# Centred feed-forward weights, separate sums of probabilities and a new opening in a fused transformer block

### What does this kernel compute?

```python
def layernorm(x, eps=1e-05):
    return (x - mean(x)) / sqrt(var(x) + eps)

def ffn(x):
    w = simulate_quantize_int4(kernel)          # 128 x 128
    return x @ w + bias + (x @ a) @ b           # rank 16

def attn(x):
    q = einsum('bld,dhk->blhk', x, Wq)
    latent = einsum('bld,dc->blc', x, Wkv_down)
    k = einsum('blc,chk->blhk', latent, Wk_up)
    v = einsum('blc,chk->blhk', latent, Wv_up)
    s = einsum('bqhd,bkhd->bhqk', q, k) / sqrt(64)
    p = softmax(where(causal, s, neg_inf))
    return einsum('bqhd,hdo->bqo', einsum('bhqk,bkhd->bqhd', p, v), Wout)

x = x + 0.5 * ffn(layernorm(x))
x = x + attn(layernorm(x))
x = x + 0.5 * ffn(layernorm(x))
```

### Which lines change?

- Both feed-forward norms move behind their matmul. The weights are multiplied once by (identity - 1/128), which takes the mean out; the raw input is transposed and multiplied, and VectorE multiplies the product by the inverse deviation while it adds the residual, in four operations of 128 columns in place of one of 512. The normalisations of `x_in` and `x2` on ScalarE and the shifts for them go.
- Sums of probabilities get buffers of their own (`totals`). Three additions of a group, over four heads each, replace six over two heads. The row sums of the first key blocks are taken from `first_probs` in `weigh_latents`; the others stay in `weigh_ones`.
- The selecting ones shrink to one strip that is read at shifted places (`row_ones`).
- The opening: the front makes the keys before the queries, the attention weights are transposed after the first feed-forward product, their copies go to ScalarE, values and output weights are combined in round -1, the keys' DMAs go out ahead of the queries', and rounds -2 and -1 have lists of their own. Batch 0 takes the first half's maxima to their transpose after one unit of the second half (before: four).
- All other places in the lists are set anew. `BUSY`, the number of filler matmuls of the closing, stays.

```diff
-A_DELAY = 4
-A_ORDER = ([(0, u) for u in HALF_UNITS] + [(1, u) for u in HALF_UNITS[:A_DELAY]] + [(0, None)]
-           + [(1, u) for u in HALF_UNITS[A_DELAY:]] + [(1, None)])
-A_UNITS = len(A_ORDER)
-MAX_T = [A_ORDER.index((half, None)) for half in range(2)]
-LAST_OF_HALF = [max(v for v, (of, u) in enumerate(A_ORDER) if of == half and u) for half in range(2)]
...
+def max_order(delay):
+
+    return ([(0, u) for u in HALF_UNITS] + [(1, u) for u in HALF_UNITS[:delay]] + [(0, None)]
+            + [(1, u) for u in HALF_UNITS[delay:]] + [(1, None)])
+
+
+MAX_ORDER, FIRST_MAX_ORDER = max_order(4), max_order(1)
...
+KEYS_UNIT, QUERY_UNIT = 3, 4
+LATENT_UNIT = QUERY_UNIT + G
...
-FIRST_NORM_AT = [40, 40, 40, 40]
-TAIL_NORM_AT = [32, 32, 32, 32]
...
-ADD_AT = [[13, 20, 20, 20, 20, 21], [29, 32, 32, 32, 32, 32], [38, 39, 44, 45, 45, 48], [48, 48, 49, 49, 54, 54]]
...
+ADD_AT = [[7, 9, 19], [27, 30, 30], [41, 41, 44], [45, 46, 48]]
...
+OPENING_FRONT_AT = [0, 5, 12, 14, 15, 19, 31, 33, 40]
+OPENING_FRONT_ACT_AT = [2, 6, 18, 29, 30, 31, 32, 36, 43]
+OPENING_NORM_AT = [9, 9, 9, 17]
+OPENING_VALUES_AT = 6
+OPENING_KEEP_AT = 6
+OPENING_SUM_AT = 0
+OPENING_STATS_AT = 4
+OPENING_LOW_AT = [13, 15, 16, 20, 31, 36]
+OPENING_NEXT_STATS_AT = 38
+OPENING_FIRST_RSTD_AT = 39
+OPENING_RSTD_AT = 37
+OPENING_BIAS_AT = 3
+
+LAST_ADD_AT = [[19, 19, 22], [24, 24, 24], [30, 30, 32], [32, 41, 41]]
 BUSY = [1, 6, 9, 1]
 WIDE_FROM = GROUP_SCORES
-ADDED = [1, 2, 3]
-GROUP_ADDS = PARTS * len(ADDED)
+GROUP_ADDS = TT - 1
...
-        group_ones = sb("group_ones", [P, G * TT, LD])
+        row_ones = sb("row_ones", [P, G * TT + LD])
...
+        totals = [sb(f"totals{i}", [P, HG, L - P]) for i in range(2)]
+        ffn_in, b_in = totals[1][:, 0, 0:D], totals[1][0:RANK, 1, 0:D]
...
+                if top and t < 0:
+                    place_max(0)
+                if is_first(t):
+                    sp.wait_ge(f_free, KEYS_UNIT + 1)
+                    place_keys(sp, par)
                 if prep:
                     stack_queries(0)
-                if top:
+                if attend and top:
...
+            nc.gpsimd.tensor_scalar(centering[:], identity[:], -1.0 / D, None, ALU.add).then_inc(const_made, 1)
+            pool.wait_ge(const_made, 6)
...
-                def add_probs(off, g, j, part):
-
-                    turn = PARTS * ADDED.index(j) + part
-                    wait_batch(pool, pv_done, t, off, STEPS, g * TT + 1)
+                def add_probs(off, g, j):
+
                     wait_batch(pool, exp_done, t, off, SCORES, scores_by(g * TT + j))
-                    if j != ADDED[0]:
-                        wait_batch(pool, added, t, off, G * GROUP_ADDS, g * GROUP_ADDS + turn - PARTS + 1)
-                    heads = slice(part * HG // PARTS, (part + 1) * HG // PARTS)
-                    total = first_probs[g % 2][:, heads, j * P:L]
-                    nc.gpsimd.tensor_tensor(total, total, probs_of(g, j)[:, heads], ALU.add).then_inc(added, 1)
+                    if j == 1:
+                        wait_batch(pool, den_done, t, off, G, g - 1)
+                    else:
+                        wait_batch(pool, added, t, off, G * GROUP_ADDS, g * GROUP_ADDS + j - 1)
+                    total = totals[g % 2][:, :, (j - 1) * P:]
+                    nc.gpsimd.tensor_tensor(total, first_probs[g % 2][:, :, P:] if j == 1 else total, probs_of(g, j)[:],
+                                            ALU.add).then_inc(added, 1)
...
+            pe.wait_ge(w_dve, 3)
+            pe.wait_ge(const_made, 6)
+            nc.tensor.matmul(score1[:, 0:D], centering[:], quant[:, 1], start=True, stop=True).then_inc(w_pe, 1)
+
+            def transpose_weights():
+
+                pe.wait_ge(w_loaded, 2 * DMA)
+                for j in range(H // 2):
+                    nc.tensor.transpose(ring[j // 4][:, (j % 4) * P:(j % 4 + 1) * P], wq_in[:, j * P:(j + 1) * P], identity[:])
+                    last = nc.tensor.transpose(ring[2][:, j * LD:(j + 1) * LD], wk_in[:, j * P:(j + 1) * P], identity[0:LD, 0:LD])
+                last.then_inc(w_pe, 1)
...
+                def row_sums(off, g, i, of, start, stop):
+
+                    row = G * TT - 1 - g * TT - i
+                    for e in range(HG):
+                        last = nc.tensor.matmul(den_bank[e * LD:(e + 1) * LD, 0:P], row_ones[:, row:row + LD],
+                                                of[:, e, :], start=start, stop=stop)
+                    return last
+
                 def weigh_latents(off, g, j):
 
                     wait_batch(pe, exp_done, t, off, SCORES, scores_by(g * TT + j))
                     if g == 0 and j == 0:
                         wait_batch(pe, lat_landed, t, off, DMA, DMA)
+                        wait_batch(pe, den_free, t, off, 1, 0)
+                        if t + off == 0:
+                            pe.wait_ge(ones_made, 1)
                     if j == 0:
+                        row_sums(off, g, 0, first_probs[g % 2][:, :, 0:P], start=(g == 0), stop=False)
                         wait_batch(pe, y_free, t, off, G, g)
                     for e in range(HG):
                         last = nc.tensor.matmul(y_bank[e * LD:(e + 1) * LD, j * P:L], lat[(par + off) % 2][:, j, :],
@@ -817,23 +871,17 @@
 
                 def weigh_ones(off, g):
 
-                    if g == 0:
-                        wait_batch(pe, den_free, t, off, 1, 0)
-                        if t + off == 0:
-                            pe.wait_ge(ones_made, G * TT)
                     if t == B:
                         stay_busy_by_columns(BUSY[0])
                     wait_batch(pe, added, t, off, G * GROUP_ADDS, (g + 1) * GROUP_ADDS)
-                    for i in range(TT):
...
                     if u in (0, 2):
-                        wait_batch(pe, f_normed, t, 2, 2, 1 + u // 2)
+                        if u == 0:
+                            wait_batch(pe, x_loaded[par], t, 2, *nth(par))
                         for i in range(TT):
-                            last = nc.tensor.transpose(bank[:, i * P:(i + 1) * P], xn[:, i, :], identity[:])
+                            if u == 2:
+                                wait_batch(pe, f_normed, t, 2, TT, i + 1)
+                            of = xn[:, i, :] if u else x_in[:, par, i, :]
+                            last = nc.tensor.transpose(bank[:, i * P:(i + 1) * P], of, identity[:])
                     elif u == 1:
                         for i in range(TT):
-                            last = nc.tensor.matmul(bank[:, i * D:(i + 1) * D], xn_t[:, i * P:(i + 1) * P], w_ffn[:],
+                            last = nc.tensor.matmul(bank[:, i * D:(i + 1) * D], x_t[:, i * P:(i + 1) * P], w_ffn[:],
                                                     start=True, stop=True)
-                    elif u < 8:
-                        if u < 7:
-                            out = bank[:]
-                            high, low = (w[:, 2 * (u - 3):2 * (u - 2)].rearrange("p j e c -> p (j e c)")
+                    elif u < LATENT_UNIT:
...
-                        wait_batch(pe, t_normed, t, -1, 1, 1)
                         for i in range(TT):
-                            last = nc.tensor.transpose(aux[:, i * P:(i + 1) * P], xn3[:, i, :], identity[:])
+                            last = nc.tensor.transpose(aux[:, i * P:(i + 1) * P], x2[:, i, :], identity[:])
                     else:
                         for i in range(TT):
-                            last = nc.tensor.matmul(aux[:, i * D:(i + 1) * D], xn3_t[:, i * P:(i + 1) * P], w_ffn[:],
+                            last = nc.tensor.matmul(aux[:, i * D:(i + 1) * D], x2_t[:, i * P:(i + 1) * P], w_ffn[:],
...
-            link(nc.vector.tensor_tensor(quant[:, 1], score0[:, 0:D], quant[:, 0], ALU.add))
-            nc.vector.tensor_scalar(w_ffn[:], quant[:, 1], 0.5, None, ALU.mult).then_inc(w_dve, 1)
+            nc.vector.tensor_tensor(quant[:, 1], score0[:, 0:D], quant[:, 0], ALU.add).then_inc(w_dve, 1)
             dve.wait_ge(w_pe, 3)
-            for i in range(2):
-                nc.vector.tensor_copy(wq_t[:, i * 4:(i + 1) * 4, :].rearrange("p j d -> p (j d)"), ring[i][:])
-            nc.vector.tensor_copy(wk_t[:].rearrange("p j c -> p (j c)"), ring[2][:, 0:H // 2 * LD]).then_inc(w_dve, 1)
+            nc.vector.tensor_scalar(w_ffn[:], score1[:, 0:D], 0.5, None, ALU.mult).then_inc(w_dve, 1)
...
+                    if prep and u == sum_at:
                         wait_batch(dve, f_full, t, 2, F_UNITS, 2)
                         wait_batch(dve, xb_made, t, 2, 1, 1)
                         wait_batch(dve, x1_saved[par], t, 0, *nth(par))
-                        nc.vector.tensor_tensor(x1[:, par].rearrange("p i d -> p (i d)"), aux[:],
-                                                xb[:].rearrange("p i d -> p (i d)"), ALU.add).then_inc(f_free, 1)
+                        wait_batch(dve, f_rstd_made, t, 2, 2, 1)
+                        for i in range(TT):
```

(63 more changed lines are left out.)

343 lines of the change are left out of this document (159 added, 184 removed).

### What does the profiler show before the change?

The page is one execution under the profiler, slowest core; times in us unless marked ns, Lnnn a source line. Parts: engine busy times, 40 slices in busy tenths (PEclk is TensorE's granted clock), DMA queues, the critical chain, the costliest instruction groups (busy, mean ns, idle before and its releaser), DMA issues. The chain is left out here.

```text
span 810.2 us, 21032 instructions
## 1 busy us (share of the span) xinstructions
PE 776.1 (96%) x7518; PEld 587.6 (73%) x7518; DVE 626.9 (77%) x1912; ACT 552.3 (68%) x1113; POOL 663.7 (82%) x694
## 2 busy tenths in 40 slices
PE   5678999999999999999999999999999999999996
PEld 4556677768777777768777777778777877867565
DVE  3589677887878877887877878787877888776774
ACT  5354776867767676876767776776767776766671
POOL 5502789989898999989898999989898998889622
PEclk9868999999999999999999999999999999999999
DMA  4356625253634526263544526263544515250000
GB/s 100 90 139 148 146 63 141 58 141 91 148 83 113 131 61 153 50 148 93 124 108 100 145 57 147 56 152 83 135 105 101 143 46 134 68 126 16 15 28 14
DMA packets 81127, 81.00 MB, mean 100 GB/s; under 512 B 16048, under 2 KB 68544, under 8 KB 81024
## 3 DMA queue, kind: packets, MB, share of 16 engines
q1 hardware_dynamic: 79232, 78.40, 40.4%
q10 hardware_dynamic: 1792, 1.26, 0.6%
HBM read 9.90 MB, written 8.39 MB: 23 GB/s over the span
## 5 line engine op out<-in xcount | busy, mean ns | idle before, releaser
L543 POOL TENSOR_TENSOR first_probs<-first_probs,later_probs 128x768 f32<-128x768 f32 x360 | 450.6, 1287 | 18.5 <-PE bank L814 15.4
L1087 DVE TENSOR_REDUCE strip_max<-bank 128x8 f32<-128x512 f32 (+1 forms) x384 | 250.1, 678 | 22.1 <-PE bank L855 21.4
L639 ACT ACTIVATE later_probs<-bank 128x512 f32<-128x512 f32 x384 | 218.1, 597 | 69.6 <-PE bank L797 38.9
L855 PE MATMUL bank<-keys,q_stack 118*128 118x512 f32 (+7 forms) x1024 | 217.2, 310 | 5.3 <-DVE strip_max L1087 2.1
L639 ACT ACTIVATE first_probs<-bank 128x384 f32<-128x384 f32 (+1 forms) x320 | 151.1, 509 | 88.2 <-PE bank L801 58.0
L855 PEld LDWEIGHTS bank<-keys,q_stack 118*128 118x128 f32 x1024 | 177.7, 194 | 19.0 <-DVE strip_max L1087 4.6
L801 PE MATMUL bank<-q_stack,keys 119*128 119x384 f32 (+1 forms) x448 | 180.1, 415 | 0.9 <-ACT first_probs L639 0.6
L1087 DVE TENSOR_REDUCE maxima<-bank 128x1 f32<-128x512 f32 (+1 forms) x192 | 129.5, 682 | 16.4 <-PE bank L855 16.3
L797 PE MATMUL bank<-q_stack,keys 119*128 119x256 f32 x512 | 113.4, 304 | 1.1 <-ACT later_probs L639 1.0
L801 PEld LDWEIGHTS bank<-q_stack,keys 119*128 119x128 f32 x448 | 81.6, 188 | 35.7 <-ACT later_probs L639 16.7
L814 PE MATMUL bank<-later_probs,lat 128*32 128x384 f32 (+2 forms) x1536 | 99.8, 383 | 0.0
(11 more groups left out here) (142 smaller groups left out, 865.0 us busy)
## 6 DMA issues: line engine op xcount, KB each, us to landing
q_stack<-q_high SPq DMA_DIRECT2D x256, 128.0 KB, 2.4
q_stack<-q_low SPq DMA_DIRECT2D x128, 128.0 KB, 2.4
out_dram<-x SPq DMA_DIRECT2D x32, 256.0 KB, 2.7
x_in<-in_L_attn_x_bld_dram SPq DMA_DIRECT2D x16, 256.0 KB, 3.2
x_back<-out_dram SPq DMA_DIRECT2D x16, 256.0 KB, 3.0
keys<-keys_staged SPq DMA_DIRECT2D x15, 192.0 KB, 2.8
keys<-keys_staged SPq DMA_DIRECT2D x30, 96.0 KB, 2.7
keys<-keys_staged SPq DMA_DIRECT2D x15, 144.0 KB, 2.6
```

Source lines behind the costliest of these rows:

```text
L543: nc.gpsimd.tensor_tensor(total, total, probs_of(g, j)[:, heads], ALU.add).then_inc(added, 1)
L639: nc.scalar.activation(out, score_bank(t, u)[:, 0:heads * cols].rearrange("p (e q) -> p e q", e=heads), ACT.Exp).then_inc(exp_done, 1)
L855: last = nc.tensor.matmul(bank[:, col:col + n], queries, strips((par + off) % 2, KC, SEEN[w]), start=True, stop=True)
L1087: nc.vector.tensor_reduce(out, bank[:].rearrange("q (b k) -> q b k", k=strip), AX.X, ALU.max).then_inc(a_free, 1)
```

### How fast was the old version?

| what | value |
| --- | --- |
| median of 3 runs | 811.04 us |
| the profiled execution's own time | 811.98 us |
| its span in the trace | 810.2 us |
| TensorE busy | 776.1 us (96%) |
| GpSimd busy | 663.7 us (82%) |
| VectorE busy | 626.9 us (77%) |
| ScalarE busy | 552.3 us (68%) |
| mean granted TensorE clock | 0.985 |

### What did the forecast say?

The prediction took TensorE to bound the kernel, with time to win only at the ends: 811.0 - 4 - 1 - 0.9 = 805.1 us. It predicted 805 us, 8 times in 10 between 799 and 810.5 us.

### Did it help?

Run time went down by 1.5%.

The changed kernel takes 799.56 us (median of 4 runs, 798.42 to 802.05) against 811.69 us of the kernel before, run beside it: ratio 0.9854, 95% interval 0.9839 to 0.987. That is 12.1 us less; 805 us had been predicted.

A forecast was written before the change was run, and what follows sets the result against it.

The forecast's parts named there:

- Rounds: Middle of the run: TensorE busy 199.91 of 200 us with unchanged matmuls, so the rounds take what they took.
- Opening: Start of the kernel: 4 us from the reordered front, at most 7.1, and 1 us from maximum units.
- maxima not at half clock: Start of the kernel: maximum units no longer done at half clock, 1 us less.
- Closing: End of the kernel: normalisation leaves the path, fillers stay; 1.25 us won, about 0.3 us given back, 0.9 us less.

### Why was the prediction right in its direction and too small?

**Rounds: predicted no change, measured -8.66 us over 13 rounds; this is the step that failed, and the main cause of the outcome.** The argument was that TensorE is busy 199.91 of 200 us with unchanged matmuls, and that what other engines are spared buys nothing by itself. The matmuls did stay the same, 461 a round, and TensorE was as busy after; but a round went from 45.81 to 45.16 us. A TensorE record of 0.40 us overlaps the next, which starts after 0.24 us, so losses and waits of some 0.1 us do not show as idle time. The change took such time out by a new order. About half of it lies at the stretches of 32-column weights: there is one fewer a round, and one costs about 0.33 us by the starts of the matmuls in and around it; a hidden wait of 0.10 us of the last feed-forward transposes for their normalisation went as well, since they now read their input as it is. The other half, 0.35 us a round, lies in steps between full-width matmuls; which of the new places took it out stays open. The new kernel with the old places was not measured.

What makes the new order possible was measured:

- With the exponentials waiting again for the ones products, as they had to while both used one buffer, the changed kernel took 824.7 us and 46.77 us a round. The own buffers of the sums are a condition. In the kernel before, joining the ones products of one group with the latents of the next made a round 0.56 us longer, since TensorE then waited 0.68 us a round for query copies that stood behind the late exponentials.
- With eight activations of 128x128 a round put back on ScalarE, the changed kernel took 826.6 us. A round took 46.3 us at a granted clock of 1.00, 1.2 us more than in the changed kernel, and in half of the rounds the clock was 0.96 and they took 47.6 us. With only GpSimd's additions cut in halves again, it took 802.1 us. ScalarE's relief is a condition too, GpSimd's a small one.
- Six of those eight activations left out of the kernel before, with its order kept, gave 810.6 us (811.7 us beside it) and 0.08 us a round, which is the hidden wait of the transposes. The relief alone is not the cause. To that extent the prediction's sentence was right: it buys nothing by itself. What it missed is that it lets a new order in.
- With the products that sum the probabilities (32-column weights) of two groups moved three places later in the changed kernel, two such stretches more a round, it took 812.3 us: the whole gain was gone with no instruction added. A round took 0.93 us more, 0.25 us of it a visible wait and 0.34 us hidden for each stretch.
- In the kernel before, joining two such stretches gave back 0.38 us a round at the narrow weights and lost 0.97 us elsewhere, so fewer stretches are not enough by themselves.

**Opening: predicted -5 us, measured -4.9 us net, by another way, so the good number is in part luck.** 4 us were to come from a first feed-forward product that no longer stands behind the transposes of the attention weights. It did begin 6.1 us sooner, but nothing of that reached the queries: their first product began at 28.66 us against 27.43, behind casts on VectorE. The first score came 7.35 us sooner (65.20 against 72.55), and round 0 gave 2.45 us back, at a granted clock of 0.93 (before 1.00). With the maxima of batch 0 in their old places the changed kernel had its first score at 74.15 us and took 805.5 us, so those places are worth 5.9 us. 31 units of maxima and not 34 stand ahead of the first score, and between the first maximum and the first score the granted clock was 0.95; it was 0.73 before, and 0.70 with the old places. The 1 us set down for "maxima not at half clock" had the right cause and the wrong weight.

**Closing: predicted -0.9 us, measured -1.0 us from the fillers' start to the store.** The fillers that stayed, 4.05 us, now end last, as read from the rows. Yet the stretch from the last batch's first score to the end is 0.32 us longer than before; the prediction had no term for that. It ran at a granted clock of 0.95 (before 1.00). Its part between the last two reciprocals of the denominators took 32.59 us at 0.95, and in the changed kernel with only GpSimd's additions cut in halves the same part took 30.98 us at 1.00, so 1.6 us of this execution are the clock.

The total, -5.9 us predicted and -12.1 us measured, misses mostly by the term of the rounds; round 14, 0.5 us longer, had no term either.

### What carries over to other kernels?

A TensorE that is busy 99.9% by its records can still be shortened by reordering: compare the starts of equal matmuls, ahead of, behind and far from a change of the weights' width or a wait, and not the busy share. Removing load from a second engine, or a wait through another buffer, may be worth nothing in the old order and be the condition of a better one, so test it both ways: removed from the old kernel and put back into the new one. Look at the granted clock round by round before a longer time is put down to a wait: half of the slow rounds' extra time here came with the clock. An order tuned this closely is brittle: a wait, two moved list entries, or a load on ScalarE each cost as much as the change had won, or more.

### What did the runs show of the hardware?

- Consecutive full-width banks of 512 columns (float32r) started 0.23 to 0.24 us apart while their records were 0.40 us long; around a stretch of 32-column weights the same step took 0.33 and 0.35 us, and the last narrow group of four before a full-width bank took 0.11 us more than one before another group, all of it counted as busy. A visit costs about 0.33 us.
- Losses below the idle time repeat: ten rounds in a row of the kernel before took 45.79 to 45.83 us each, and nine of the one without six normalisations 45.73 to 45.74 us, so even 0.08 us a round can be told. The kernel after had one round of 45.52 us among rounds of 45.1 us.
- With ScalarE's load back, the granted clock between 114 and 708 us fell to 0.98 on the mean (after: 1.00), together with TensorE's new waits of up to 1.0 us a round. Of twelve rounds six were at 1.00 (46.3 us) and six at 0.96 (47.6 us), with the same 1.0 us of idle time in each.
